# Filling the last routing turn around a mixture of experts, making scatter numbers ahead, and reordering a causal cross-attention stage

## The diff under test

It has four parts. (1) In the last routing turn, `combined_keys` (the 8 matmuls of L961) and the first two context pieces, `contexts(0)` and `contexts(1)`, are done inside PE's turn, with two banks (1 and 4) used in turn for all pieces; the copies of pieces 0 and 1 stand inside ACT's list. The other three pieces wait until the scatters of the last turn's first half have landed, and are followed by three matmuls of 512 columns whose result is not used (`WARM`). (2) `shifts2` of the last turn goes from two POOL instructions to one on DVE, and half 0's `shifts2`, `locations`, `rows` and `gates` go ahead of `statistics2(3, 1)`. (3) POOL makes the integers of expert e+1 before it scatters expert e. (4) Ahead of the middle stage PE waits for the even experts' scatters and does three more unused matmuls; in the stage, the mask is a bfloat16 tile that PE adds to the scores in PSUM, `exps` reads PSUM and no longer sums, `shares` sums on DVE, `last_tokens` goes from DVE to POOL for all groups but the last, `last_tokens_t` writes bank 0 or 4 in place of 3 or 7, and all three orders change, so that `scores(g+2)` stand ahead of `attention(g)`.

```diff
+CONTEXT_BANKS = (1, 4)
+WARM = 3
...
-            def shifts2(i, half):
...
+            def shifts2(i):
...
             for p in two:
-                shifts2(NI - 1, TT_HALVES[p])
                 scatters(NI - 1, p, TT_HALVES[p])
...
-            for e in range(NE):
+            def numbers(e):
                 b, nth = e % NBUF, e // NBUF
                 if nth:
                     pool.wait_ge(y_out[b % 2], 32 * (2 * nth - 1 + b // 2))
                 pool.wait_ge(xe_in[b], 32 + 16 * nth)
                 pool.tensor_copy(token_of[b][:, :], xe[b][:, :, AT_TOKEN].bitcast(U32)).then_inc(token_of_ready, 1)
...
+            numbers(0)
+            pool.wait_ge(tokens_kept, 16 * NB)
+            for e in range(NE):
+                if e + 1 < NE:
+                    numbers(e + 1)
+                pool.wait_ge(token_of_ready, 1 + e + 1)
+                hold(pool, y_ready, 1 + e + 1)
...
+            def last_tokens(g):
+                p = g % 2
+                pool.wait_ge(croot3_ready, g + 1)
+                if g >= 2:
+                    pool.wait_ge(xt3_mm, g - 1)
+                for t in range(BT):
+                    ins = pool.tensor_scalar(xh[p][:, t, :], x_all[:, g * BT + t, 0:D], cmv3[p][:, t, 0:1], crstd[p][:, t:t + 1],
+                                             ALU.subtract, ALU.mult)
+                ins.then_inc(cxh_ready, 1)
...
+            for g in range(NB - 1):
+                last_tokens(g)
...
# ACT
                 if g >= 2:
-                    act.wait_ge(x3_ready, g - 1)
-                for t in range(BT):
-                    ins = act.activation(sc[p][:, t, :], sc[p][:, t, :], ACT.Exp, bias=cbias[p][:, t:t + 1],
-                                         scale=cscale[p][:, t:t + 1], accum_out=csum[p][:, t:t + 1])
+                    act.wait_ge(cpt_mm, g - 1)
+                    act.wait_ge(csum_ready, g - 1)
+                for t in range(BT):
+                    ins = act.activation(sc[p][:, t, :], bank[4 * p + 1][:, t * TK:(t + 1) * TK], ACT.Exp, bias=cbias[p][:, t:t + 1],
+                                         scale=cscale[p][:, t:t + 1])
                 ins.then_inc(cexp_ready, 1)
...
+            for g in range(NB):
+                exps(g)
+                if g >= 3:
+                    last_tokens_out(g - 3)
+                if g + 2 < NB:
+                    tokens_out(g + 2)
+                if g + 2 < NB:
+                    roots2(g + 2)
+                probabilities_out(g)
+                if g:
+                    roots3(g - 1)
+            last_tokens_out(NB - 3)
             last_tokens_out(NB - 2)
...
# PE
+            def contexts(n):
+
+                lo, hi = pieces[n]
+                if n == 0:
+                    pe.wait_ge(u_ready, NB)
+                elif n == 1:
+                    pe.wait_ge(x1_ready, NB - 1)
+                else:
+                    pe.wait_ge(cc_ready, n - 1)
+                pe.matmul(bank[CONTEXT_BANKS[n % 2]][:, 0:hi - lo], centre[:, :], ctx_row[:, lo:hi],
+                          start=True, stop=True).then_inc(cc_mm, 1)
...
                 attention(i, 0)
                 if more:
                     keys_values(i + 1, 0)
+                else:
+                    combined_keys()
                 probabilities_t(i, 1)
                 attended_t(i, 0)
                 if more:
                     keys_values(i + 1, 1)
+                else:
+                    contexts(0)
                 attention(i, 1)
...
                 logits(i, 0)
+                if not more:
+                    contexts(1)
...
             places(NI - 1, TT_HALVES[1])
...
+            pe.wait_ge(scattered[(NI - 1) % 2][0], 16 * BT * (NI // 2))
+            contexts(2)
+            contexts(3)
+            contexts(4)
+            pe.wait_ge(cc_ready, 4)
+            for _ in range(WARM):
+                pe.matmul(bank[4][:, :], centre[:, :], ctx_row[:, 0:512], start=True, stop=True)
...
             pe.wait_ge(y_ready, 1 + NE)
             pe.wait_ge(ctx_in, 16)
+            pe.wait_ge(y_out[0], 32 * (NE // 2))
+            for _ in range(WARM):
+                pe.matmul(bank[1][:, :], centre[:, :], ctx_row[:, 0:512], start=True, stop=True)
...
+                pe.matmul(bank[4 * p + 1][:, 0:BT * TK].rearrange("p (b k) -> p b k", b=BT), ident_bf[:, :],
+                          causal[:, :].unsqueeze(1).broadcast_to([P, BT, TK]), start=False, stop=True).then_inc(csc_mm, 1)
...
             tokens_t(0)
+            tokens_t(1)
             scores(0)
...
+            tokens_t(2)
+            for g in range(NB):
+                probabilities_t(g)
                 if g + 2 < NB:
                     scores(g + 2)
...
+                attention(g)
+                if g >= 2:
+                    last_tokens_t(g - 2)
+                if g + 3 < NB:
+                    tokens_t(g + 3)
             last_tokens_t(NB - 2)
...
# DVE
+            def shifts2(i, of):
+                tiles = slice(i * TT + of.start, i * TT + of.stop)
+                dve.wait_ge(root2_ready, part(i, of))
+                dve.scalar_tensor_tensor(out=x_all[:, tiles, AT_SHIFT], in0=mv2[:, of, 0], scalar=-1.0, in1=x_all[:, tiles, AT_RSTD],
+                                         op0=ALU.mult, op1=ALU.mult).then_inc(rstd2_ready, 1)
...
                     choices(i, TT_HALVES[0])
                     choice_shift(i, TT_HALVES[0])
+                    shifts2(i, TT_HALVES[0])
+                    locations(i, TT_HALVES[0])
+                    rows(i, TT_HALVES[0])
+                    gates(i, TT_HALVES[0])
                 statistics2(i, 1)
...
-                step(dve.tensor_tensor(sc[p][:, :, :], bank[4 * p + 1][:, 0:BT * TK].rearrange("p (b k) -> p b k", b=BT),
-                                       causal[:, :].unsqueeze(1).broadcast_to([P, BT, TK]), ALU.add))
-                dve.tensor_reduce(cmax[p][:, :], sc[p][:, :, :], AXX, ALU.max, negate=True).then_inc(cmax_ready, 1)
+                    dve.wait_ge(cbias_ready, g - 1)
+                dve.tensor_reduce(cmax[p][:, :], bank[4 * p + 1][:, 0:BT * TK].rearrange("p (b k) -> p b k", b=BT), AXX, ALU.max,
+                                  negate=True).then_inc(cmax_ready, 1)
...
                 dve.wait_ge(cexp_ready, g + 1)
+                dve.tensor_reduce(csum[p][:, :], sc[p][:, :, :], AXX, ALU.add).then_inc(csum_ready, 1)
+                dve.wait_ge(csum_ready, g + 1)
                 step(dve.reciprocal(csum[p][:, :], csum[p][:, :]))
...
+            statistics2(2)
+            for g in range(NB):
+                if g:
+                    add_attention(g - 1)
+                    statistics3(g - 1)
+                shares(g)
+                if g + 3 < NB:
+                    statistics2(g + 3)
+                if g + 2 < NB:
+                    maximum(g + 2)
+                    biases(g + 2)
```

125 lines of the change are left out of this document (46 added, 79 removed).

## The computation

```python
x = x + xattn0(layernorm(x), ctx)      # 16 heads, 4 keys per head, gathered from ctx
x = x + moe(layernorm(x))              # top 1 of 16 experts, capacity 256, 128 -> 512 -> 128
x = x + causal_xattn(layernorm(x), ctx, ctx)   # 128 queries x 77 keys, one head of width 128
x = x + peer(layernorm(x))             # dense FFN + 4 heads of top 8 of 512 key pairs
```

```python
# moe: gate = softmax(x @ Wg); idx = argmax; loc = place of the token in its expert
# tokens with loc < 256 go to expert_in[idx, loc]; out = relu(in @ w1) @ w2, times gate
# causal_xattn: scores = q @ k.T * d**-0.5, masked to k <= q, softmax over k, @ v
```

## Baseline

| | |
|---|---|
| median of 3 runs | 486.14 us (486.07 to 488.97) |
| the profiled execution's own time | 488.88 us |
| its span, first to last instruction | 487.1 us |
| stage 1 with the scatters behind it | 0 to about 96 us |
| experts, PE from its first transpose | 99.7 to 164.4 us |
| middle stage, tokens in hand until `xh` of the last group | 173.8 to 234.8 us |
| PEER layer | 234.8 to 487.1 us |

### Profiler output for the unedited kernel

One profiled execution on the slowest core, in us unless ns is written; L12 is line 12 of the kernel. 1 busy time (PEld: TensorE's weight loads), 2 busy tenths in 40 slices (PEclk: granted clock), 3 DMA queues, 4 the chain that ended last, 5 costly groups with the idle time before them and its releaser, 6 DMA issues.

```text
span 487.1 us, 9530 instructions
## 1 busy us (share of the span) xinstructions
PE 412.6 (85%) x2597; PEld 338.1 (69%) x2597; DVE 366.7 (75%) x1499; ACT 336.8 (69%) x638; POOL 315.1 (65%) x241
## 2 busy tenths in 40 slices
PE   3999899489999449798688999888999889998876
PEld 2787678168998438787366767766777777677765
DVE  3799987113333238887899999999999999999981
ACT  3466352244445035665679999999999999999995
POOL 5126666505555500000389999999999999999993
PEclk9999995769999855755979999999999999999998
DMA  6996112116776160000000000000000000000000
GB/s 196 342 267 199 50 45 89 45 44 197 200 201 184 43 173 1 12 1 2 11 11 12 11 22 22 22 11 11 22 22 22 11 16 16 22 22 16 17 8 16
DMA packets 46515, 32.02 MB, mean 66 GB/s; under 512 B 4155, under 2 KB 42651, under 8 KB 46491
## 3 DMA queue, kind: packets, MB, share of 16 engines
q1 hardware_dynamic: 42635, 25.01, 18.5%
q0 software_dynamic: 2624, 6.43, 3.7%
q10 hardware_dynamic: 1232, 0.31, 0.3%
HBM read 19.02 MB, written 10.62 MB: 61 GB/s over the span
## 4 chain that ended last, share of the span: by engine, by line
POOL 36%; PE 24%; issue 14%; DVE 14%; ACT 8%; DMA 3%; POOLq 1%; ACTq 0%; DVEq 0%; SPq 0%
POOL arena_sb L497 20%; POOL arena_sb L489 12%; PE banks L985 6%; PE banks L995 6%; DVE picked_sb L1547 5%; POOL slot_rows L446 3%; ACT sc_sb L694 3%; DVE xh_sb L1472 1%; ACT arena_sb L763 1%; PE banks L1040 1%; PE banks L892 1%; ACT xn_sb L533 1%; DMA bv_sb<-bv 1%; PE banks L1049 1%; PE banks L978 1%
## 5 line engine op out<-in xcount | busy, mean ns | idle before, releaser
L497 POOL TENSOR_TENSOR arena_sb<-arena_sb,picked_sb 128x1096 f32<-128x1096 f32 (+1 forms) x46 | 151.8, 3329 | 10.1 <-DVE picked_sb L1547 10.1
L489 POOL TENSOR_TENSOR arena_sb<-near_sb,sim_y_sb 128x1024 f32<-128x1024 f32 (+1 forms) x32 | 74.1, 2338 | 69.7 <-DVE near_sb L1512 69.7
L1547 DVE SCALAR_TENSOR_TENSOR picked_sb<-arena_sb,best_sb,banks 128x548 f32<-128x548 f32 x128 | 90.3, 777 | 0.2 <-POOL arena_sb L489 0.2
L763 ACT ACTIVATE arena_sb<-arena_sb,bsum_sb 128x548 f32<-128x548 f32 x124 | 83.0, 742 | 8.3 <-DVE bsum_sb L1555 7.4
L1129 PEld LDWEIGHTS banks<-ident_sb,arena_sb 128*128 128x128 f32 x496 | 57.8, 153 | 24.7 <-issue 16.2
L1129 PE MATMUL banks<-ident_sb,arena_sb 128*128 128x128 f32 x496 | 61.8, 279 | 5.0 <-DVE arena_sb L1560 5.0
L755 ACT ACTIVATE arena_sb<-arena_sb 128x2192 f32<-128x2192 f32 x32 | 65.6, 2051 | 0.2
L483 POOL DMA_INDIRECT token_rows<-arena_sb,token_of_sb x32 | 30.7, 960 | 37.0 <-DVE arena_sb L1399 28.6
L1094 PEld LDWEIGHTS banks<-xt_sb,w_up_t_sb 128*128 128x128 f32 x256 | 32.8, 200 | 19.5 <-ACT w_t_sb L529 17.5
L1119 PE MATMUL banks<-w_down_t_sb,h_sb 128*128 128x128 f32 x256 | 35.8, 285 | 8.9 <-DVE x_all_sb L1566 8.9
L1094 PE MATMUL banks<-xt_sb,w_up_t_sb 128*128 128x128 f32 x256 | 36.9, 290 | 6.6 <-ACT w_t_sb L529 5.9
(11 more groups left out here) (180 smaller groups left out, 838.0 us busy)
## 6 DMA issues: line engine op xcount, KB each, us to landing
w_sb<-w SPq DMA_DIRECT2D x32, 256.0 KB, 3.5
slot_rows<-arena_sb POOLq DMA_DIRECT2D x4, 528.0 KB, 6.1
arena_sb<-slot_rows SPq DMA_DIRECT2D x16, 132.0 KB, 2.2
x_all_sb<-x SPq DMA_DIRECT2D x8, 256.0 KB, 3.3
token_rows<-x_all_sb SPq DMA_DIRECT2D x8, 256.0 KB, 2.7
x_all_sb<-token_rows SPq DMA_DIRECT2D x8, 256.0 KB, 4.8
xt_sb<-x_t_sb SPq DMA_DIRECT2D x32, 64.0 KB, 1.9
out<-x_all_sb SPq DMA_DIRECT2D x32, 64.0 KB, 1.5
```

Source lines behind the costliest of these rows:

```text
L489: pool.tensor_tensor(vv[p][:, 0:n, 0:DENSE].rearrange("p h (i j) -> p h i j", i=XI), near[p][:, 0:n, TOP:2 * TOP].unsqueeze(3).broadcast_t ...
L497: pool.tensor_tensor(pp[p][:, heads, :], pp[p][:, heads, :], picked[p][:, heads, :], ALU.mult).then_inc(weighed, 1)
L763: ins = act.activation(pp[p][:, h, :], pp[p][:, h, :], ACT.Silu, scale=bsum[p][:, h:h + 1])
L1547: ins = dve.scalar_tensor_tensor(out=picked[p][:, h, :], in0=vv[p][:, h, 0:WIDE], scalar=best[p][:, h, TOP - 1:TOP], in1=scores_of(p), op0 ...
```

## On the chip

The edit saved 3.4% of the run time.

The changed kernel takes **469.93 us** (median of 4 runs, 469.64 to 471.49) beside 486.11 us for the kernel before (4 runs): a ratio of 0.966, 95% interval 0.9636 to 0.9685. A later series of the same kernel on another chip gave 470.18 us (6 runs) and 0.9657 [0.9632, 0.9681]. The forecast was 469.0 us, in a range of 463 to 479.

A forecast was written before the change was run, and what follows sets the result against it. PE bounds the experts, waits the middle stage, and POOL, ACT and DVE the untouched PEER layer. From the profiled 488.88 us, 2.8 + 2.3 + 0.8 + 14.8 = 20.7 gives 468.2; with one clock slip 469, range 463 to 479.

The forecast's parts named there:

- Scatters: Last routing turn: shift on DVE and half 0's rows earlier let POOL's last scatter start 2.8 us sooner, at least 1.3.
- Pieces and fills ahead of the experts: Before the experts: three context pieces and three fills fit the wait and speed the first matmuls, 2.3 us, between 0 and 2.3.
- Fills ahead of the middle stage: Before the middle stage: three unused matmuls end before the tokens arrive, cost 0, at most +0.5 us.
- DVE's group: Middle stage: DVE's list takes 5.2 us a group instead of 6.56 and binds at the full clock.
- POOL's `xh`: Middle stage: four tensor_scalars at 560 ns, 2.3 us a group on an idle engine, showing only at the end.
- The end of the stage: Middle stage's last piece, from add and statistics to the last `xh`: 10.0 us, including 2.4 for POOL.
- The clock: Middle stage: TensorE's full clock is likeliest, with slips; one slip of about 1 us was added.
- Rival B: Middle stage: clock falls to 1.2 GHz and mostly stays, PE binds at 6.1 us a group; 476 us, chance 0.30.
- Rival C: Middle stage: a new wait in ACT's order or of POOL behind DVE keeps groups at 6.5 us; 481.5 us, chance 0.13.
- Rival D: Middle stage: POOL becomes the bound; losing needs 2.0 us for one `xh` tensor_scalar; 494 us, chance 0.03.
- Rival E: Whole kernel: the 2.7 us between profile and median lie outside the shortened stages, gains are whole; 464 us, chance 0.11.
- The contention rule: Middle stage: `biases` on DVE may wait behind POOL, eight times 0.56 us, 4.5 us, giving 473.5 us.

The follow-up runs named there:

- middle_only: The kernel before with the new middle stage alone, no fills and nothing moved around the experts: 476.94 us, ratio 0.9799.
- tail: The changed kernel with `xh` of groups 5 and 6 on DVE, `exps(7)` ahead of `roots3(5)`, `roots3(7)` ahead of copies waiting for keys: 466.49 us.
- old_order: The changed kernel with the middle stage's three lists in the earlier kernel's orders, sums on ScalarE, `last_tokens_t` writing bank 3 or 7: 485.03 us.
- xh_on_dve: The changed kernel with `last_tokens` of every group on DVE, behind `statistics3`: 473.87 us, ratio 0.9731.
- sums_act: tail_fill with the exponentials' sums on ScalarE again, and four unused POOL subtractions in groups 0 and 1 as a price probe: 465.26 us.
- tail_fill: tail with one unused matmul of 256 columns in every middle-stage group, ahead of the next scores: 466.39 us, ratio 0.9606.

## Afterwards

### Why the prediction was right, and where it was not

The forecast of 469.0 us met the median to 0.9 us, but by two misses that cancel, which is luck. The sum started from a profiled execution 2.8 us over the median of before, and it took off 19.9 us (20.7 less a slip of 1 us, rounded), where the medians moved by 16.2, so 3.7 too much. Against the same profiled execution the gain was 19.0 us. The mechanism, DVE's list at some 5.2 us a group, is as forecast.

- **Scatters, 2.8:** 3.4 in the traces, last start 90.62 where 90.7 to 91.5 was said. The row of scatters is closed, as argued. Against the second look at the old routing (92.81) it is 2.2. Over the twelve profiled executions with the new routing the last start lies at 90.26 to 90.91. No run puts the shift back on POOL by itself.
- **Keys and contexts in PE's turn, 0:** POOL's closed row of scatters shows no wait for them. No run undoes this part alone, so the 0 is not measured.
- **Pieces and fills ahead of the experts, 2.3:** 2.3 in the traces, the first sixteen matmuls 3.69 us. Taking the fills away showed 1.6 us at this place and 2.5 in all; so the mechanism is shown, and the size is right to about 1 us. One premise was wrong, without harm in this execution: the six matmuls did not run at a mixed price of 1.22 but at 1.2 GHz for 5.17 us and then faster, and ended at 95.84. In two other executions they ended earlier and the first sixteen took 5.38 us; the forecast did not have this case.
- **Numbers ahead, 0.8:** 0.9 at the tokens. The run without it lost 3.6 by the median; the remainder is open.
- **Fills ahead of the middle stage, cost 0:** right as a cost (tokens 167.2, fills end 166.25), but this was also where a gain was left out. They are worth 2.2 us at the start of the stage in the trace and 3.6 +/- 1.8 us in the medians. The forecast used them only as a reason for the clock.
- **DVE's group, 5.2:** 5.12 to 5.19, and shown from both sides: 6.07 with 1.12 us of work more, 4.61 with 0.44 less. `shares`, put at 0.8, took 0.83 (0.44 + 0.18 and gaps). DVE did not wait for attention in the full groups; it did in the last two, 0.52 and 1.69 us.
- **PE's group:** 15.84 us in four groups at 0.92, 4.0 each, so under DVE. That PE binds at the low clock shows in the first stretch of middle_only, 10.60 of 10.60 us busy; the 6.1 us a group was not seen, since no full group of the new order ran at 0.50 throughout.
- **POOL's `xh`, 2.3 a group: the term that was mis-sized.** It took 3.12, 792 ns each. The earlier trace rows was the nearest row, but of another form (a constant and no second operation). In the full groups this cost nothing. At the end it lay on the path: 3.12 against 2.4, 0.7 us of the 2.1 by which the end (12.1 us) missed its 10.0.
- **The end of the stage, 10.0: the other mis-sized term.** Two more terms of it are long, and TensorE was at the low clock there (0.50 over the transposes, 0.68 over the keys): the transposes of group 6 took 1.11 us for 0.6 and the keys 2.66 for 2.0, together 1.2 us; the rest, 0.2, is in the first term. (The terms named for the end add up to 10.1, not 10.0.) Up to `add_attention(6)` the sum was right to 0.2 us (36.4 for 36.2), so this end is where the middle stage's 12.4 instead of 14.8 comes from. The run called tail, which took waits out of the end, gained 3.0 us.
- **The clock, "full with slips":** 1.00 at the start, 0.92 in the groups, 0.74 in the last piece. By the prediction's own sign, that the clock holds, this step is only half right: it was 0.57 from 192 to 196 us and 0.50 from 204 to 211. Rival B (mostly 0.50) fell; the one slip of 1 us was too few. With the old orders (old_order) it was 0.50 from 173 to 203 us.
- **Rival C** (a wait takes the removed one's place) did not happen here, but old_order shows that it was near: with `last_tokens_t` one group behind instead of two, POOL's `xh` is that wait and the time is 485.0 us.
- **Rival D** fell, 0.79 against the 2.0 us it needed.
- **Rival E** did not come. Its 464 is also not what its terms give: the median of before less 20.7 is 465.4. By middle_only most of the 2.7 us lay inside the stretches that were shortened.
- **The contention rule.** `biases`, which reads two SBUF tiles, took 0.16 us each time in xh_on_dve, where POOL stands still, and in the changed kernel 0.23, 0.19, 0.19, 0.19 and 0.16 us beside POOL's `xh` (185.83 above is one). That is 0.16 us in all, and not the 0.56 each of a full wait. The Trainium skill (SBUF — State Buffer, Who interferes with whom) calls the port pair that VectorE and GpSimd share an exclusive lock, and says that a VectorE instruction with two SBUF inputs contends with a GpSimd instruction that reads SBUF. The trace does not bear out a wait of that length for this pair, and the 473.5 us that it gave did not come.

### What to carry to other kernels

Moving work to an idle engine is free only if the consumer stands far enough behind: the same four POOL instructions cost nothing in a full group when their reader stands two groups behind, and in the old orders, with the reader one group behind, the kernel was some 8 us slower with them than without (part of it perhaps through the clock). So price a move together with the order it will stand in, and look at the last group by itself, where the slack has run out. Read a filler in more than one execution: here the same three matmuls helped in most and ended too early in some. When one engine's list sets a loop, undo and add work on it in turn: a step that follows both ways (4.61, 5.13, 6.07 us here) settles the question. And if the profiled execution lies over its median, take a second look at the stretches that the sum uses before calling a gain one's own.

### What the runs showed of the hardware

- A GpSimd tensor_scalar of 128x128 in float32 with two operations took 792 ns with two scalars from SBUF and 647 ns with two constants at the same place (sums_act); one with one constant and one operation took 560 ns in the set-up.
- Three unused matmuls of 512 columns took 4.39 us ahead of the middle stage, most of it at 0.50, and the clock was 0.99 between their end and the first real matmul; where they met 1.00 they took 2.81 us, TensorE then stood for 2.4 to 2.6 us, and the stage began at 0.50 (three profiled executions).
- With one more matmul of 256 columns in every group the clock was 1.00 for 37.8 us and then 0.50 for 3.2 (tail_fill), at no gain where VectorE set the time.
- In middle_only the stage began at 0.50 with TensorE busy 10.60 of its first 10.60 us, and the clock had risen to 1.00 before their end (181 to 182 us).
- A VectorE tensor_tensor of 128x4 with two SBUF inputs took 0.16 us beside an idle GpSimd and 0.16 to 0.23 us beside GpSimd's tensor_scalars of 0.79 us.
